# The gate of a head's output moved behind the skip, in a fused mLSTM and feed-forward block

### What is the reference?

```python
x_skip = x_c @ W_skip.T + b_skip
r_t = xn @ W_up_r.T + b_up_r
h = o * hs                                   # hs: the recurrence's output
hn = _layernorm(h.reshape(Bs, Sl, H, HD), mh_g, mh_b).reshape(Bs, Sl, HID)
out = (hn + x_skip) * jax.nn.silu(r_t)
return out @ W_down.T + b_down + x
```

### What does the change do?

GpSimd's norm of a tile ended in two products and one sum over the tile: hid * rstd, hid * (gate * gain), + (skip * gate). VectorE made skip * gate (`gate_skip`) and GpSimd gate * gain (`gain`) ahead of it. Both are gone; the norm now multiplies by the gain, adds the skip, and multiplies by the gate, in five steps over the tile with the subtraction of the mean.

```diff
-            def gain(b, h, c):
-
-                pool.wait_ge(skip_gated, tile_of(b, h, c) + 1)
-                nc.gpsimd.tensor_tensor(sr[c][:], sr[c][:], mhg_all[:], ALU.mult).then_inc(gain_ready, 1)
...
-                pool.wait_ge(gain_ready, tile_of(b, h, c) + 1)
-                link(nc.gpsimd.tensor_tensor(flat, flat, sr[c][:], ALU.mult))
-                nc.gpsimd.tensor_tensor(flat, flat, sk[c][:], ALU.add).then_inc(out_ready[c], 1)
+                link(nc.gpsimd.tensor_tensor(flat, flat, mhg_all[:], ALU.mult))
+                link(nc.gpsimd.tensor_tensor(flat, flat, sk[c][:], ALU.add))
+                nc.gpsimd.tensor_tensor(flat, flat, sr[c][:], ALU.mult).then_inc(out_ready[c], 1)
...
-                    gain(b, h, 0)
                     scaled = norm_scale(b, h, 0)
                     norm(b, h, 0, *scaled)
                     if front:
                         front_base(kind, n + 1, (h + 1) % 2)
-                    gain(b, h, 1)
                     norm(b, h, 1, *norm_scale(b, h, 1))
...
-            def gate_skip(b, h, c):
-
-                nc.vector.tensor_tensor(sk[c][:], sk[c][:], sr[c][:], ALU.mult).then_inc(skip_gated, 1)
...
                             k_weighted(kind, b, h, 0)
-                            gate_skip(b, h, 0)
...
                                 mix_low(n + 1, 0)
                                 mix_low(n + 1, 1)
-                            gate_skip(b, h, 1)
```

More of the change, by code:

```diff
@@ L638, in mlstm_rwkv_block @@
         mh_stats_ready = sem("mh_stats_ready")
-        skip_gated = sem("skip_gated")
-        gain_ready = sem("gain_ready")
         out_ready = [sem(f"out_ready{c}") for c in range(2)]
@@ L1161, in _ @@
         def _(pool):
-            TILE_STEPS = 11
+            TILE_STEPS = 12
             def front_base(kind, n, h):
```

### What does the profiler show before the change?

The page is one execution under the profiler, slowest core; times in us unless marked ns, Lnnn a source line. Parts: engine busy times, 40 slices in busy tenths (PEclk is TensorE's granted clock), DMA queues, the critical chain, the costliest instruction groups (busy, mean ns, idle before and its releaser), DMA issues.

```text
span 1680.3 us, 37020 instructions
## 1 busy us (share of the span) xinstructions
PE 1636.9 (97%) x12792; PEld 1458.7 (87%) x12792; DVE 1264.2 (75%) x2833; ACT 754.0 (45%) x1793; POOL 1030.5 (61%) x1506
## 2 busy tenths in 40 slices
PE   7899999999999999999999999999999999999996
PEld 5788888988889888888988889898888998888995
DVE  4587777787777787777787777788777778777774
ACT  3444345444445444444544444534444544434541
POOL 6175656675656666556666565666565667565665
PEclk9999999999999999999999999999999999999998
DMA  7101111101111101111101111101111110111110
GB/s 235 33 23 48 44 51 50 35 25 47 44 50 50 38 22 50 47 44 50 50 14 45 47 44 50 51 26 34 47 44 50 50 35 25 47 44 51 51 31 22
DMA packets 112396, 77.61 MB, mean 46 GB/s; under 512 B 7904, under 2 KB 108640, under 8 KB 112368
## 3 DMA queue, kind: packets, MB, share of 16 engines
q1 hardware_dynamic: 109904, 77.26, 16.0%
q10 hardware_dynamic: 2464, 0.01, 0.1%
HBM read 68.33 MB, written 8.91 MB: 46 GB/s over the span
## 4 chain that ended last, share of the span: by engine, by line
PE 81%; DVE 9%; issue 4%; DMA 1%; ACT 1%; POOL 1%; SPq 0%; POOLq 0%; ACTq 0%; DVEq 0%
PE ring L751 13%; PE ring L753 11%; PE ring L752 11%; PE ring L829 9%; PE ring L831 8%; PE ring L830 8%; PE num_ps L874 5%; PE sc_ps L845 4%; PE num_ps L867 3%; PE ring L854 2%; DVE mixed_lo L1338 2%; PE ring L745 2%; PE sc_ps L884 2%; DVE mixed L1327 2%; PE ring L895 1%
## 5 line engine op out<-in xcount | busy, mean ns | idle before, releaser
L1120 ACT ACTIVATE k_w<-sr 128x512 f32<-128x512 f32 x64 | 40.2, 629 | 325.7 <-DVE sr L1429 325.7
L1195 POOL TENSOR_TENSOR sr<-sr,mhg_all 128x512 f32<-128x512 f32 x64 | 82.1, 1283 | 147.7 <-DVE sk L1444 147.7
L1189 POOL TENSOR_SCALAR_AFFINE_SELECT dec<-dec 128x1024 f32<-128x1024 f32 x64 | 70.5, 1102 | 153.2 <-ACT dec L1112 153.1
L1112 ACT ACTIVATE dec<-dec,cols_aw 128x128 f32<-128x128 f32 x512 | 153.2, 395 | 0.0
L751 PE MATMUL ring<-xc_hi,wk_hi 128*128 128x256 f32 x512 | 148.0, 289 | 0.0
L753 PE MATMUL ring<-xc_hi,wq_lo 128*128 128x256 f32 x512 | 144.9, 283 | 0.0
L752 PE MATMUL ring<-xc_lo,wk_hi 128*128 128x256 f32 x512 | 144.8, 283 | 0.0
L751 PE MATMUL ring<-xc_hi,wq_hi 128*128 128x256 f32 x512 | 144.8, 283 | 0.0
L752 PE MATMUL ring<-xc_lo,wq_hi 128*128 128x256 f32 x512 | 144.8, 283 | 0.0
L753 PE MATMUL ring<-xc_hi,wk_lo 128*128 128x256 f32 x512 | 144.7, 283 | 0.0
L1181 POOL TENSOR_TENSOR base<-base,xa 128x512 f32<-128x512 f32 x32 | 41.5, 1297 | 152.1 <-DVE xa L1409 152.1
(11 more groups left out here) (246 smaller groups left out, 5654.1 us busy)
## 6 DMA issues: line engine op xcount, KB each, us to landing
dec<-row_scratch SPq DMA_DIRECT2D x128, 256.0 KB, 4.1
g_all<-row_scratch SPq DMA_DIRECT2D x64, 256.0 KB, 3.9
xin<-in_L_attn_x_dram SPq DMA_DIRECT2D x32, 256.0 KB, 2.7
out_dram<-base SPq DMA_DIRECT2D x64, 128.0 KB, 1.9
stage<-in_L_attn_W_q_dram SPq DMA_DIRECT2D x1, 1024.0 KB, 7.3
stage<-in_L_attn_W_k_dram SPq DMA_DIRECT2D x1, 1024.0 KB, 9.9
stage<-in_L_attn_W_v_dram SPq DMA_DIRECT2D x1, 1024.0 KB, 6.7
stage<-in_L_attn_W_o_dram SPq DMA_DIRECT2D x1, 1024.0 KB, 8.9
```

The source lines that it names most:

```text
L1112: ins = nc.scalar.activation(dec[c][:, j, i, :], dec[c][:, j, i, :], ACT.Exp, scale=-1.0, bias=cols_aw[:, c, hd:hd + 1])
L1189: nc.gpsimd.affine_select(out=d, in_=d, compare_op=ALU.is_ge, fill=0.0, base=0, pattern=[[0, H], [1, T]], channel_multiplier=-1).then_inc( ...
L1195: nc.gpsimd.tensor_tensor(sr[c][:], sr[c][:], mhg_all[:], ALU.mult).then_inc(gain_ready, 1)
```

### How long did it take before?

| | |
|---|---|
| median of three runs | 1682.38 us |
| profiled execution, its time | 1682.08 us |
| its span | 1680.3 us |
| TensorE busy | 1636.9 us (97%) |
| VectorE busy | 1264.2 us (75%) |
| GpSimd busy | 1030.5 us (61%) |
| ScalarE busy | 754.0 us (45%) |
| chain that ended last | PE 81%, DVE 9%, issue 4%, others 1% or less |

### Did it help?

Change in run time: +0.57%.

The kernel became slower: 1692.24 us against 1681.85 us (medians of six runs each), a ratio of 1.0057 with a 95% interval of 1.0044 to 1.007. The profiled execution has a span of 1690.5 us against 1680.3 us.

What follows compares the result with a forecast made beforehand. The prediction took TensorE, busy 97% of the span, to bound the kernel. A wait shortened by 15 x 0.6 = 9 us, with gain and loss about cancelling in the last half, gave 1674 us, range 1668.5 to 1682.5.

Steps and rivals of the forecast that it cites:

- The bank's wait: TensorE's wait ahead of the down projection of a half's first tile ends about 0.6 us sooner, 15 times: 9 us.
- The first tile: Without the gain product beside VectorE there, statistics come about 0.7 us sooner; the norm ends some 0.6 us later, not 1.3.
- two base additions: Behind the first tile's norm, shifted by 0.6 us, they cost mixed_lo a little less or up to half a us more.
- those 12.3 us were nearly all there was to win: TensorE's one repeated mid-kernel idle time is 12.3 us in 15 waits, about 0.8 us in every second half.
- a longer norm matters only to the transposes that read it: Transposes need the norm several us later, except in the last half, where gain and loss about cancel.
- The strongest way to a slower end: Base additions move 1.3 us, delaying mixed_lo; the wait grows about 0.5 us in 15 halves, to 1690 us; slower overall: 0.13.

### Why was the prediction wrong?

The forecast was 1674 us, 0.5% faster; measured were 1692.24 us, 0.6% slower. The main cause: in every half, GpSimd's norm of the second tile (tile 1) runs beside VectorE's gate rows, a chain of short steps that prepares the gates of the next half, and a large GpSimd step there holds the VectorE step beside it until it ends. The change moved the product with the gain from ahead of that norm into it, so that the gate rows are held once more, about 1.1 us a half. ScalarE empties the bank of the second q products (the q eviction) only behind the gate rows, and TensorE, whose last k products had next to no slack behind that (0.05 us), waits 25.5 us in 31 halves. The wait of 12.3 us for the feed-forward's bank that the change saved is less.

With the change in tile 1 alone the wait for the q eviction was 25.3 us, with the change in tile 0 alone there was none, and with the gain product of tile 1 put back ahead of its norm, VectorE's product of skip and gate still gone, it fell to 1.7 us and the time to that of the kernel before. Tile 0 has a smaller share: changed alone, it cost 0.3%.

The mean durations of five VectorE steps of that stretch (kact_lo, row_i, the scans row_F and row_m, rows_aw), added up for each kernel, beside TensorE's wait for the q eviction:

| kernel | sum per half, us | wait, us | time, ratio to before |
|---|---|---|---|
| before | 0.68 + 0.85 + 1.60 + 1.57 + 0.41 = 5.11 | not listed | 1 |
| after | 0.97 + 1.21 + 1.60 + 1.57 + 0.84 = 6.20 | 25.5 | 1.0057 |
| after, tile 1's gain product on 8 of 512 columns | 5.19 | not listed | 0.9876 |
| after, all of tile 1's wide steps on 8 columns | 2.79 | not listed | 0.982 |
| tile 1 as before, tile 0 changed | 5.11 | not listed | 1.0028 |
| tile 0 as before, tile 1 changed | 6.20 | 25.3 | 1.0042 |
| after, tile 1's gain product ahead of its norm | 5.29 | 1.7 | 0.9999 |

The wait is there when the sum is 6.2 us and all but gone at 5.3 us. With the gain product of tile 1 nearly removed (that kernel leaves out most of the gain there) the kernel took 1661.8 us, 20 us less than before the change: the wait for the q eviction does not come up, and ahead of the down products, where the bank's wait was, TensorE spends 16.9 us less.

Point by point:

- The bank's wait: it was forecast that the wait of 12.3 us for the feed-forward's bank ends about 0.6 us sooner in 15 halves, 9 us, as VectorE's product of skip and gate ahead of it is taken out. Right in direction and too small: the wait is not in the list after the change, and it returns, 13.7 us, with tile 1 put back to what it was. The convolution's product became shorter as well, 674 instead of 853 ns in the mean, as GpSimd's gain product no longer stands beside it; the forecast had no term for that.
- The first tile: VectorE's state product no longer stands behind GpSimd's gain product. Right, 0.42 us instead of 1.31. Counted from the step that takes up the denominators (den, at 846.37 us before and 850.10 us after the change), the statistics begin 0.9 us sooner, where 0.7 was forecast, and the norm ends 0.1 us later, where 0.6 was forecast.
- GpSimd's two base additions behind the first tile's norm were said to cost VectorE's mixed_lo up to half a us if they shift: they cost it nothing, 1206 ns a step in the mean before and after.
- That those 12.3 us were nearly all there was to win, and that a longer norm matters only to the transposes that read it, so that outside the last half it costs nothing: this is the step that failed. It asked who waits for the norm's result, and not who runs beside it. TensorE waits for tile 1's norm in the last half only. But VectorE's gate rows ran beside it, and only 0.05 us lay between the end of the q eviction and the k products that wait for it. What was put at nothing cost 25.5 us of listed wait, 27.5 us from start to start. The forecast looked at such holds only in the first tile and around the base additions.
- The strongest way to a slower end named 1690 us, close to the 1692.24 measured, through a longer wait for the bank. That wait vanished; the number was met by chance, through another mechanism.

The Trainium skill, in "SBUF — State Buffer", section "Who interferes with whom", states that a VectorE instruction with two inputs in SBUF, the on-chip memory of the tiles, contends with a GpSimd instruction that reads SBUF, and that the pair of ports which the two engines share is an exclusive lock. The traces agree: rows_aw, with two inputs in SBUF, ended 0.26 us behind the end of the GpSimd step beside it, at 1.33 us instead of 0.41.

### What carries over to other kernels?

Before a step is moved to another place on GpSimd, look at what VectorE does at that place, and not only at who reads the result: a GpSimd step of 1.3 us that shares its stretch with a chain of short VectorE steps can lengthen that chain by nearly its own length (here 1.1 us a half). Such a hold is inside an instruction's duration (rows_aw, 1.33 us instead of 0.41) and in no list of waits, so compare the same instruction's durations across the trace, and distrust a short step that takes twice as long as elsewhere. A wait that is not listed is not slack: here one chain held TensorE up by 0.8 us in every second half, another ended 0.05 us ahead of TensorE's need, and shortening the first while lengthening the second lost time.

### What did the runs show that was not expected?

The gate rows were held already in the kernel before the change. With tile 1's wide GpSimd steps nearly removed the two scans took 0.68 and 0.74 us instead of 1.60 and 1.57, and the five steps 2.79 us instead of 5.11. After the change, in the second halves, the five VectorE steps and GpSimd's five wide steps take turns, one by one: a scan that looks like 1.6 us of work is a wait of about 0.9 us for one GpSimd step and about 0.7 us of its own, and GpSimd's steps in turn grow, from 1.27 to as much as 1.63 us for the product with the gain in the first halves.
